# Two graph-attention layers on 8 cores: the second layer's work on chunks 2 to 14 placed in the chunk that follows, its last rows tile by tile, and unused matmuls in two waits of the end

## Chip, cores and metric

The kernel runs on the 8 cores of one Trainium2 chip, one program without any exchange between the cores. The metric is the device time in microseconds (us) of the slowest core. A granted clock of 1.00 in a profile is TensorE at 2.4 GHz, 0.5 is 1.2 GHz; a stretch in between holds both levels.

## What is computed

There are 8192 nodes with 128 features, and an adjacency of 8192 x 8192 int32, of which each core needs the 8192 x 1024 part that belongs to its own 1024 nodes for the second layer, and all of it for the first.

```python
def layer0(x, adj):                       # scores depend on the neighbour alone
    h = tanh(x @ W0 + b0); e = (h @ a0)[:, 0]
    w = where(adj > 0, exp(e - rowmax), 0)
    return (w / w.sum(1)) @ (x @ W0)

def layer1(x, adj):                       # scores depend on both ends
    h = x @ W1
    e = leaky_relu((h @ a1[:D])[:, None] + (h @ a1[D:])[None, :], 0.01)
    return elu(softmax(where(adj > 0, e, -1e12), axis=1) @ h)

x = layernorm(x + layer0(x, adj))
x = layernorm(x + layer1(x, adj))
```

## The kernel before

**Blocks and chunks.** Every core makes the first layer for all 8192 nodes, in 16 chunks c of 512 nodes. A chunk's adjacency comes in 16 blocks b of 1 MB (128 partitions x 2048 int32), so there are 256 blocks n = 16 c + b. SP's queue loads block n into one of four slots of `raw` (L376); the slot is free once VectorE (DVE) has made a mask of block n-4 (`make_mask`, L915: greater than zero, times a weight, to bf16, in one of three `masks` buffers). TensorE (PE) adds each mask to the chunk's sums with 32 matmuls (`add_block`, L479). Mask n waits until PE has used mask n-3.

**Between two chunks** the sums become node features: `stage_sums` (ScalarE, ACT), `norm` and `center` (DVE), `turn_x1` (PE transposes), `store_x1` (ACT), `project` (PE, L520 and L523), `store_h` (ACT), and `ed_shift` (DVE, L979 on), which raises the largest score so far.

**The second layer** takes the neighbours a chunk at a time, in 8 steps s for the core's own 1024 nodes (two halves of four). `rows1_c` and `rows1_d` weight the chunk's rows (DVE, L1000 to L1012). For each step DVE makes a mask (`mask_c`, L1042, 128x512), GpSimd (POOL) makes its complement in the adjacency (`mask_d`, L1209), and PE adds 16 matmuls (`add_step`, L550). After four steps a half's sums are in PSUM, and `flush` (DVE, L1058, four instructions) adds them to `acc`. Three waits join the engines: `mask_c` of step s waits until PE has done step s-4 (from chunk 14 on it has buffers of its own and doesn't); `flush` of a half waits for its last step; the first step of a half (`begin_steps`) waits for the flush of the half before it, since both use the same banks.

**The order** on each in-order engine is written out by tables: an entry gives the block, counted from the start of the following chunk, after which a part stands. Of the three numbers in the first tables, the first is the usual one, the second is chunk 0's and the third is chunk 14's. `due` and `due_steps` look them up:

```python
for n in range(BLOCKS):
    make_mask(n)            # DVE; add_block(n) on PE
    ...
    for c, s in due_steps(n, STEPS_VEC, FIRST_VEC, STEPS_VEC, LATE_VEC):
        mask_c(c, s)        # add_step(c, s) on PE by STEPS_PE, mask_d(c, s) on POOL
    for c, half in due_steps(n, FLUSH_VEC, FIRST_FLUSH, FLUSH_VEC, LATE_FLUSH):
        flush(c, half)
```

An entry over 15 lies in the chunk after the following one. So the usual chunk's steps stand behind blocks 13 to 15 of the following chunk and 0 to 5 (DVE) or 7 (PE) of the next, and its flushes behind blocks 3 and 8 of that one.

**The end.** After block 255 chunk 15 goes through the same parts without anything beside it: `norm_last`, `center`, `turn_x1`, `project`, `ed_shift`, the rows, then `last_half` twice on PE (L582), then ELU, residual and the last layernorm, in two halves that alternate between DVE (`ends_...`) and ACT (`finish`, `apply`).

Of the kernel before, what the change touches and what calls it, by code (L numbers as in the profile page):

```python
# [58 lines left out]
FIRST_VEC, FIRST_PE, FIRST_FLUSH = (15, 16, 17, 18, 24, 25, 26, 27), (16, 17, 18, 19, 25, 26, 27, 28), (21, 30)  # L59
LATE_VEC, LATE_PE, LATE_FLUSH = (7, 7, 8, 9, 10, 10, 11, 12), (9, 9, 10, 11, 11, 12, 12, 13), (12, 14)  # L60
# [25 lines left out]
def gat_kernel(nc, x, xT, adj, W0, b0, a0, W1, W1T, a1, out):  # L86
# [8 lines left out]
    def due(n, at):  # L95


        usual, first, late = at if isinstance(at, tuple) else (at, at, at)
        for c in range(max(n // B - 2, 0), C - 1):
            if n == (c + 1) * B + {0: first, C - 2: late}.get(c, usual):  # L100
                return c
        return None

    def due_steps(n, *times):
# [17 lines left out]
    with ExitStack() as ctx:  # L122
# [269 lines left out]
        def _(pe):  # L392
# [226 lines left out]
        def _(act):  # L619
# [632 lines left out]
```

## Time and profile before

| | us |
|---|---|
| median of 3 runs | 920.51 (919.36 to 921.09) |
| the profiled execution | 917.4 |
| its span, core 4 (the slowest) | 915.6 |
| spans of cores 0 to 7 | 914.6, 901.7, 909.9, 915.2, 915.6, 906.6, 901.3, 912.9 |
| PE busy / DVE busy / POOL busy, core 4 | 737.5 / 676.0 / 220.4 |
| read from HBM, core 4 | 277.02 MB |

A row of the timeline gives start, duration, engine, line, operation and tiles, the number of instructions merged, and in brackets the idle time of the engine before it with what ended it. A timeline's durations overlap a little: from the start of one row to the start of the next is what an instruction costs a busy engine.

### The profile page before, as it was taken

How to read it: one execution, taken by the hardware profiler on the slowest of the kernel's cores; microseconds unless marked ns; L12 is line 12 of the kernel's file. 1: busy time of each engine (PE TensorE's matmuls, PEld its weight loads, DVE VectorE, ACT ScalarE, POOL GpSimd, SP SyncE). 2: the span in 40 equal slices, each digit the busy share in tenths (PEclk: the TensorE clock that was granted, in tenths of full speed). 3: DMA queues.
4: the chain of work that ended last, by engine and by line, in shares of the span. 5: the costliest groups of instructions: out<-in, count | busy, mean ns of one | idle time of the engine just before them, and what ended most of it. 6: DMA issues, size and time to landing. Idle time of an engine off the chain costs nothing.

```text
span 915.6 us, 24131 instructions; the slowest of 8 cores (901.3 to 915.6 us)
## 1 busy us (share of the span) xinstructions
PE 737.5 (81%) x10738; PEld 691.3 (75%) x10738; DVE 676.0 (74%) x1276; ACT 178.0 (19%) x385; POOL 220.4 (24%) x127
## 2 busy tenths in 40 slices
PE   6977969888878787879878788888878787978853
PEld 2676868778878787879778787888878786977843
DVE  0499768886768778676768778686868767689766
ACT  3679961001001010101001010100101010101034
POOL 0000003321323323032322323132422402234400
PEclk9999999999989999999999899999979999999977
DMA  8979999999999999999999999999998999998400
GB/s 249 334 254 309 335 339 344 323 336 310 323 337 298 340 318 339 324 338 331 338 348 315 339 312 335 328 335 316 332 349 292 336 315 337 329 332 316 181 1 24
DMA packets 44376, 279.11 MB, mean 305 GB/s; under 512 B 5232, under 2 KB 6640, under 8 KB 11760
## 3 DMA queue, kind: packets, MB, share of 16 engines
q1 hardware_dynamic: 43552, 277.43, 90.3%
q8 instruction: 84, 1.38, 0.6%
q10 hardware_dynamic: 720, 0.13, 0.1%
q14 instruction: 20, 0.16, 0.1%
HBM read 277.02 MB, written 0.52 MB: 303 GB/s over the span
## 4 chain that ended last, share of the span: by engine, by line
DMA 36%; DVE 29%; PE 28%; issue 4%; ACT 2%; DVEq 0%; SPq 0%; ACTq 0%
DMA raw<-adj 35%; PE psum L479 15%; DVE masks L915 14%; PE psum L550 6%; DVE late L1058 3%; PE psum L398 2%; DVE y L947 2%; DVE stats L927 2%; PE psum L520 2%; PE psum L523 1%; ACT own L666 1%; PE psum L514 1%; DVE own L1042 1%; DVE rows L920 1%; DMA own<-xT 1%
## 5 line engine op out<-in xcount | busy, mean ns | idle before, releaser
L479 PE MATMUL psum<-rows,masks 128*128 128x129 f16 (+1 forms) x8192 | 539.8, 226 | 141.4 <-DVE masks L915 128.5
L479 PEld LDWEIGHTS psum<-rows,masks 128*128 128x128 bf16 x8192 | 509.2, 101 | 161.8 <-DVE masks L915 154.2
L915 DVE TENSOR_SCALAR masks<-raw,wg 128x2048 bf16<-128x2048 int32 (+1 forms) x250 | 335.9, 1355 | 104.3 <-DMA raw<-adj 94.7
L1209 POOL TENSOR_TENSOR late<-own,late 128x512 bf16<-128x512 fp8e4 x112 | 204.3, 1833 | 630.6 <-DVE late L1042 630.6
L550 PE MATMUL psum<-late 128*128 128x129 f16 x1792 | 125.3, 223 | 1.4 <-POOL late L1209 1.4
L550 PEld LDWEIGHTS psum<-late 128*128 128x128 bf16 x1792 | 112.9, 99 | 2.2 <-POOL late L1209 1.6
L1058 DVE SCALAR_TENSOR_TENSOR late<-late,factors,psum 128x387 f32<-128x387 f32 (+1 forms) x112 | 46.1, 474 | 76.3 <-PE psum L550 76.3
L1042 DVE SCALAR_TENSOR_TENSOR late<-es_bc,neg_ed,own 128x512 bf16<-128x512 f32 x112 | 90.7, 810 | 0.0
L666 ACT ACTIVATE own<-masks 128x2048 fp8e4<-128x2048 bf16 x32 | 60.0, 1899 | 4.9 <-DVE masks L915 4.9
L687 ACT ACTIVATE log_var<-mv,eps 128x4 f32<-128x4 f32 x18 | 5.3, 297 | 218.0 <-DVE mv L930 218.0
L678 ACT ACTIVATE staged<-psum 128x258 f32<-128x258 f32 (+1 forms) x30 | 11.3, 384 | 150.9 <-PE psum L479 150.9
L1012 DVE SCALAR_TENSOR_TENSOR late<-h,weights,late 128x128 f16<-128x128 f32 x128 | 35.2, 345 | 0.6
L725 ACT ACTIVATE weights<-h,biases 128x4 f32<-128x4 f32 x32 | 7.8, 292 | 131.2 <-issue 119.9
L708 ACT ACTIVATE h<-psum 128x260 f32<-128x260 f32 x32 | 10.6, 384 | 97.2 <-PE psum L523 97.2
L699 ACT ACTIVATE x1T<-psum 128x512 f32<-128x512 f32 x15 | 9.0, 597 | 88.0 <-PE psum L514 88.0
L398 PE MATMUL psum<-own,W_sb 128*128 128x512 f32 x32 | 19.0, 739 | 7.4 <-DMA own<-xT 7.4
L523 PEld LDWEIGHTS psum<-W_sb,x1T 128*128 128x128 f32 x128 | 17.7, 200 | 8.2 <-issue 8.2
L733 ACT ACTIVATE late<-h,weights 128x128 f16<-128x128 f32 x64 | 20.5, 391 | 0.5
L398 PEld LDWEIGHTS psum<-own,W_sb 128*128 128x128 f32 x32 | 6.8, 231 | 18.0 <-issue 14.2
L520 PE MATMUL psum<-x1T,W_sb 128*128 128x512 f32 x32 | 18.2, 651 | 0.7 <-ACT x1T L701 0.7
L523 PE MATMUL psum<-W_sb,x1T 128*128 128x130 f32 x128 | 17.8, 284 | 0.0
L947 DVE SCALAR_TENSOR_TENSOR y<-staged,rden,x_in 128x128 f32<-128x128 f32 x60 | 17.1, 348 | 0.5
(133 smaller groups left out, 375.3 us busy)
## 6 DMA issues: line engine op xcount, KB each, us to landing
raw<-adj SPq DMA_DIRECT2D x242, 1024.0 KB, 10.6
late<-adj SPq DMA_DIRECT2D x10, 1024.0 KB, 13.2
own<-xT SPq DMA_DIRECT2D x16, 256.0 KB, 8.6
x_in<-x SPq DMA_DIRECT2D x16, 256.0 KB, 10.9
raw<-adj SPq DMA_DIRECT2D x8, 256.0 KB, 4.6
masks<-adj SPq DMA_DIRECT2D x1, 1024.0 KB, 11.1
rows<-adj SPq DMA_DIRECT2D x1, 1024.0 KB, 14.1
out<-masks SPq DMA_DIRECT2D x1, 256.0 KB, 2.3
```

The source lines that it names most:

```text
L398: nc.tensor.matmul(psum[:, q % GROUP], W0_sb[:], xT_sb[:, q * CW:(q + 1) * CW], start=True, stop=True).then_inc(hidden_ready, 1)
L479: last = nc.tensor.matmul(psum[:, sum_bank(c, half), pair * DE:pair * DE + width], mask[:, t * CW + i * P:t * CW + (i + 1) * P], rows[:, b ...
L520: nc.tensor.matmul(psum[:, ed_bank(c)], W1_sb[:, D + 1:DE].to_broadcast([P, P]), x1T[:], start=True, stop=True).then_inc(ed_spread, 1)
L523: last = nc.tensor.matmul(psum[:, (BANK_A, BANK_B)[t // 2], (t % 2) * DE:(t % 2 + 1) * DE], x1T[:, t * P:(t + 1) * P], W1_sb[:], start=Tru ...
L550: last = nc.tensor.matmul(step_place(c, half, kind, i), mask[:, i * P:(i + 1) * P], rows1[:, c % 2, t, kind, part, 0:DW], start=(t == 0 an ...
L666: nc.scalar.activation(own[:, c, b * GROUP:(b + 1) * GROUP].rearrange("p t w -> p (t w)"), masks[:, n % MASKS], ACT.Sign, saturate=False). ...
L915: nc.vector.tensor_scalar(masks[:, n % MASKS, part], raw_block(n)[:, part], 0.0, mask_w[:, b:b + 1], ALU.is_gt, ALU.mult).then_inc(masks_r ...
L947: last = nc.vector.scalar_tensor_tensor(out=y[:, t], in0=sums(t), scalar=rden[:, t:t + 1], in1=x_in[:, c % 2, t], op0=ALU.mult, op1=ALU.add)
L1012: last = nc.vector.scalar_tensor_tensor(out=rows1[:, c % 2, t, kind, 1, 0:D], in0=h[:, t, 0:D], scalar=weights1[:, c % 2, kind, t:t + 1], ...
L1042: nc.vector.scalar_tensor_tensor(out=mask1(c, s, 0), in0=es_bc[:, half], scalar=neg_ed[:, c % 2, t:t + 1], in1=own[:, half, c * CT + t], o ...
L1058: steps.did(nc.vector.scalar_tensor_tensor(out=to, in0=to, scalar=factors[:, c % 2, kind:kind + 1], in1=of, op0=ALU.mult, op1=ALU.add))
L1209: nc.gpsimd.tensor_tensor(mask1(c, s, 1), own[:, half, c * CT + t], mask1(c, s, 0), ALU.subtract).then_inc(mask_d_ready, 1)
```

## The change

Every chunk from 2 to 14 gets the same times, all inside the following chunk: steps behind blocks 6 to 11 on DVE, 8 to 13 on PE, flushes behind 12 and 15. Chunks 0 and 1 have their own numbers. The three numbers are now those of chunk 0, chunk 1 and all others. At the end, PE may start on a tile of rows when that tile is there, `ends_shift` stands behind the rows, the weighting of the second half stands ahead of the ELU of the first, and PE gets 14 and 12 matmuls of 512 columns whose result nobody reads.

```diff
-NORM, CENTER, TURN_X1, PROJECT, STORE_H = (3, 3, 2), (4, 4, 3), (4, 4, 3), (6, 6, 4), (7, 7, 4)
-ED_SHIFT, ROWS1_C, ROWS1_D = (11, 12, 5), (12, 15, 6), (12, 15, 7)
-STEPS_VEC, STEPS_PE, FLUSH_VEC = (13, 14, 15, 16, 17, 18, 20, 21), (14, 15, 16, 17, 20, 21, 22, 23), (19, 24)
...
-LATE_VEC, LATE_PE, LATE_FLUSH = (7, 7, 8, 9, 10, 10, 11, 12), (9, 9, 10, 11, 11, 12, 12, 13), (12, 14)
+WARM = 14, 12
+NORM, CENTER, TURN_X1, PROJECT, STORE_H = (3, 3, 1), (4, 4, 2), (4, 4, 2), (6, 6, 3), (7, 7, 3)
+ED_SHIFT, ROWS1_C, ROWS1_D = (12, 11, 4), (15, 12, 5), (15, 12, 6)
+STEPS_VEC = (15, 16, 17, 18, 24, 25, 26, 27), (13, 14, 15, 16, 17, 18, 19, 20), (6, 6, 7, 8, 8, 9, 10, 11)
+STEPS_PE = (16, 17, 18, 19, 25, 26, 27, 28), (14, 15, 16, 17, 18, 19, 20, 21), (8, 8, 9, 10, 10, 11, 12, 13)
+FLUSH_VEC = (21, 30), (18, 22), (12, 15)
...
+            def keep_clock(matmuls):
+                for _ in range(matmuls):
+                    nc.tensor.matmul(psum[:, sum_bank(LAST - 1, 1)], rows[:, 0, 0, 0:P], rows[:, 0:2, :, 0:P],
+                                     start=True, stop=True, skip_group_check=True)
...
+            keep_clock(WARM[0])
             turn_x1(LAST)
             project(LAST)
+            keep_clock(WARM[1])
             last_half(0)
...
-                for t in range(CT):
-                    steps.did(nc.vector.tensor_scalar(rows1[:, c % 2, t, 0, 0, 0:D], h[:, t, 0:D],
-                                                      weights1[:, c % 2, 0, t:t + 1], None, ALU.mult))
-                steps.settle()
-                low1(c, 0)
+                for t in range(CT + 1):
+                    if t < CT:
+                        steps.did(nc.vector.tensor_scalar(rows1[:, c % 2, t, 0, 0, 0:D], h[:, t, 0:D],
+                                                          weights1[:, c % 2, 0, t:t + 1], None, ALU.mult))
+                    if t >= 1:
+                        dve.wait_ge(vec_steps, steps.n - (t < CT))
+                        low1(c, t - 1, 0).then_inc(rows_c_ready, 1)
...
-            ends_shift()
             mask_c(LAST, 0)
             rows1_c(LAST)
+            ends_shift()
...
-            ends_elu(0)
             ends_add(1, 1)
             ends_weights(1)
+            ends_elu(0)
             ends_shift_out(0)
```

On ACT the end's order becomes weigh(0), weigh(1), root(0), apply(0), root(1), apply(1); before it was weigh, root and apply of the first half, then of the second.

On PE, in chunk 14 (the steps are those of chunk 13; x224 is seven blocks of 32), before, from the fourth step of the first half on:

```order
L550 MATMUL psum<-late 128x129 x16
L479 MATMUL psum<-rows,masks 128x129 x96
L514 MATMUL psum<-ident,y 128x128 x4
L550 MATMUL psum<-late 128x129 x16
L479 MATMUL psum<-rows,masks 128x129 x32
L550 MATMUL psum<-late 128x129 x16
L479 MATMUL psum<-rows,masks 128x129 x32
L520 MATMUL psum<-x1T,W_sb 128x512
L523 MATMUL psum<-W_sb,x1T 128x130 x4
L550 MATMUL psum<-late 128x129 x16
L479 MATMUL psum<-rows,masks 128x129 x32
```

Now, from block 3 of a chunk on (L480 is the block, L551 the step):

```order
L480 MATMUL psum<-rows,masks 128x129 x32
L521 MATMUL psum<-x1T,W_sb 128x512
L524 MATMUL psum<-W_sb,x1T 128x130 x4
L480 MATMUL psum<-rows,masks 128x129 x160
L551 MATMUL psum<-late 128x129 x32
L480 MATMUL psum<-rows,masks 128x129 x32
L551 MATMUL psum<-late 128x129 x16
L480 MATMUL psum<-rows,masks 128x129 x32
L551 MATMUL psum<-late 128x129 x32
L480 MATMUL psum<-rows,masks 128x129 x32
```

The three blocks between the two halves are gone: the fourth step of the first half and the first of the second now stand together (the last L551 x32), both behind block 10.

On DVE, the same place now, from block 6 of a chunk (L927 is a block's mask, L1056 a step's mask, L1074 the flush of the first half, behind block 12):

```order
L927 TENSOR_SCALAR masks<-raw,wg 128x2048
L1025 SCALAR_TENSOR_TENSOR late<-h,weights,late 128x128 x4
L1056 SCALAR_TENSOR_TENSOR late<-es_bc,neg_ed,own 128x512 x2
L927 TENSOR_SCALAR masks<-raw,wg 128x2048
L1056 SCALAR_TENSOR_TENSOR late<-es_bc,neg_ed,own 128x512
L927 TENSOR_SCALAR masks<-raw,wg 128x2048
L1056 SCALAR_TENSOR_TENSOR late<-es_bc,neg_ed,own 128x512 x2
L927 TENSOR_SCALAR masks<-raw,wg 128x2048
```

Before, each of these step masks stood alone, behind blocks 13, 14 and 15 of the chunk before and 0, 1, 2, 4 and 5 of this one, and blocks 6 to 12 had none. Now two pairs stand together (behind 6 and 8).

At the end on DVE, before, from the second half's first addition on (L1094 adds, L1102 and L1104 weigh, L1125 to L930 are `ends_elu`):

```order
L1094 SCALAR_TENSOR_TENSOR late<-psum,al_be,late 128x129 x4
L1125 SCALAR_TENSOR_TENSOR x_own<-masks,x_own 128x512
L1129 SCALAR_TENSOR_TENSOR masks<-masks,x_own 128x512
L927 BN_STATS stats<-masks 128x6 x4
L930 BN_AGGR mv<-stats 128x2 x4
L1094 SCALAR_TENSOR_TENSOR late<-psum,al_be,late 128x129 x4
L1102 TENSOR_SCALAR ends<-late 128x4
```

Now both additions (x8) and the weights stand ahead of the first ELU:

```order
L1111 SCALAR_TENSOR_TENSOR late<-psum,al_be,late 128x129 x8
L1119 TENSOR_SCALAR ends<-late 128x4
L1121 RECIPROCAL ends<-ends 128x4
L1142 SCALAR_TENSOR_TENSOR x1_own<-masks,x1_own 128x512
L1146 SCALAR_TENSOR_TENSOR masks<-masks,x1_own 128x512
L939 BN_STATS stats<-masks 128x6 x4
```

So the second half's weights reach ACT while DVE works on the first half's ELU.

## Rows read from the trace of the kernel before

**Rows 1.** Busy time by stretch, core 4: busy us, granted clock, DMA share, GB/s.

```profile
400.00:700.00 300.00, 247.81 (x3745) 238.22 (x3742) 226.40 (x412) 26.73 (x94) 81.53 (x44) 0.94 0.98 329
410.00:413.20 3.20, 1.48 (x14) 1.48 (x15) 2.98 (x7) 0.00 (x0) 0.00 (x0) 0.70 1.02 353
872.20:882.60 10.40, 4.92 (x15) 3.19 (x14) 5.09 (x23) 1.19 (x4) 0.00 (x0) 0.67 0.00 0
```

**Rows 2.** The page's costliest groups: count, busy, mean ns, idle before and releaser.

```profile
L1058 DVE SCALAR_TENSOR_TENSOR late<-late,factors,psum 128x387 f32<-128x387 f32 (+1 forms) x112 | 46.1, 474 | 76.3 <-PE psum L550 76.3
```

**Rows 3.** Timeline of DVE in chunk 7, core 4.

```profile
405.75 0.16 DVE L941 TENSOR_SCALAR den<-staged 128x4 f32<-128x4 f32 x1
...
408.54 1.63 DVE L1058 SCALAR_TENSOR_TENSOR late<-late,factors,psum 128x387 f32<-128x387 f32 x4
410.38 1.28 DVE L915 TENSOR_SCALAR masks<-raw,wg 128x2048 bf16<-128x2048 int32 x1 [0.22 <-DVE late L1058]
...
432.20 0.68 DVE L979 TENSOR_REDUCE ed_top<-psum 128x1 f32<-128x512 f32 x1
...
433.84 1.28 DVE L915 TENSOR_SCALAR masks<-raw,wg 128x2048 bf16<-128x2048 int32 x1
435.04 0.18 DVE L1000 CAST late<-weights 128x8 f16<-128x8 f32 x1
...
438.35 1.28 DVE L915 TENSOR_SCALAR masks<-raw,wg 128x2048 bf16<-128x2048 int32 x1
439.54 0.75 DVE L1042 SCALAR_TENSOR_TENSOR late<-es_bc,neg_ed,own 128x512 bf16<-128x512 f32 x1
```

**Rows 4.** Timeline of PE in the same chunk, core 4.

```profile
411.73 3.40 PE L479 MATMUL psum<-rows,masks 128*128 128x129 f16 x32 [3.79 <-DVE masks L915]
414.96 0.60 PE L514 MATMUL psum<-ident,y 128*128 128x128 f32 x4
415.40 1.09 PE L550 MATMUL psum<-late 128*128 128x129 f16 x16
416.33 2.03 PE L479 MATMUL psum<-rows,masks 128*128 128x129 f16 x32
418.20 1.09 PE L550 MATMUL psum<-late 128*128 128x129 f16 x16
...
420.99 1.07 PE L520 MATMUL psum<-x1T,W_sb 128*128 128x512 f32 x2
421.90 1.06 PE L523 MATMUL psum<-W_sb,x1T 128*128 128x130 f32 x8
```

**Rows 5.** Timeline of DVE, core 4: blocks 48, 54, 246, and two step masks of chunk 14.

```profile
185.30 1.84 DVE L915 TENSOR_SCALAR masks<-raw,wg 128x2048 bf16<-128x2048 int32 x1 [0.41 <-DMA raw<-adj]
...
205.30 3.32 DVE L915 TENSOR_SCALAR masks<-raw,wg 128x2048 bf16<-128x2048 int32 x2
...
834.16 1.28 DVE L915 TENSOR_SCALAR masks<-raw,wg 128x2048 bf16<-128x2048 int32 x1
...
849.76 2.25 DVE L1042 SCALAR_TENSOR_TENSOR own<-es_bc,neg_ed,own 128x512 bf16<-128x512 f32 x2
```

**Rows 6.** Timeline of POOL, core 4, chunk 15: the complement mask made meanwhile.

```profile
848.73 2.07 POOL L1209 TENSOR_TENSOR own<-own 128x512 bf16<-128x512 fp8e4 x1 [0.63 <-DVE own L1042]
```

**Rows 7.** Timeline of PE, core 4, chunk 15 and the end.

```profile
860.04 1.09 PE L550 MATMUL psum<-late,own 128*128 128x129 f16 x16 [2.96 <-DVEq L1061]
...
876.88 1.12 PE L514 MATMUL psum<-ident,y 128*128 128x128 f32 x4 [4.67 <-DVE y L936]
878.68 2.07 PE L520 MATMUL psum<-x1T,W_sb 128*128 128x512 f32 x2 [0.69 <-ACT x1T L701]
880.54 1.93 PE L523 MATMUL psum<-W_sb,x1T 128*128 128x130 f32 x8
```

**Rows 8.** Timeline of DVE, core 4, the second half's ELU and last layernorm.

```profile
908.42 0.69 DVE L1125 SCALAR_TENSOR_TENSOR x_own<-masks,x_own 128x512 f32<-128x512 f32 x1 [2.88 <-ACT masks L784]
...
911.76 0.16 DVE L1138 SCALAR_TENSOR_TENSOR ends<-mv,rstd 128x4 f32<-128x4 f32 x1 [0.60 <-ACT rstd L689]
```

More of the change, by code:

```diff
@@ L95, in due, with due_steps @@
     def due(n, at):
-        usual, first, late = at if isinstance(at, tuple) else (at, at, at)
         for c in range(max(n // B - 2, 0), C - 1):
-            if n == (c + 1) * B + {0: first, C - 2: late}.get(c, usual):
+            if n == (c + 1) * B + (at[min(c, 2)] if isinstance(at, tuple) else at):
                 return c
         return None
-    def due_steps(n, *times):
+    def due_steps(n, times):
         found = []
         for c in range(max(n // B - 3, 0), min(n // B, C - 1)):
-            at = times[{0: 1, C - 3: 2, C - 2: 3}.get(c, 0)]
+            at = times[min(c, 2)]
             found += [(c, s) for s in range(len(at)) if n == (c + 1) * B + at[s]]
@@ L319, in gat_kernel @@
         exp1_done = sem("exp1_done")
+        factors_ready = sem("factors_ready")
         high1_ready = sem("high1_ready")
@@ L607, in _ @@
                         part(c)
-                for c, s in due_steps(n, STEPS_PE, FIRST_PE, STEPS_PE, LATE_PE):
+                for c, s in due_steps(n, STEPS_PE):
                     add_step(c, s)
+            keep_clock(WARM[0])
             turn_x1(LAST)
             project(LAST)
+            keep_clock(WARM[1])
             last_half(0)
@@ L726, in rows1_high @@
                                                 bias=biases[:, c % 2, kind:kind + 1], scale=(1.0, SLOPE)[kind])
+                last.then_inc(exp1_done, 1)
                 if c >= 1:
@@ L729, in rows1_high @@
                         last = nc.scalar.activation(factors[:, c % 2, n:n + 1], biases[:, c % 2, 2:3], ACT.Exp, scale=scale)
-                last.then_inc(exp1_done, 1)
+                    last.then_inc(factors_ready, 1)
                 act.wait_ge(exp1_done, c + 1)
@@ L776, in _, with weigh @@
                 nc.scalar.activation(elu[:, i], h_mean, ACT.Copy, scale=lone[:, i:i + 1]).then_inc(lone_scaled, 1)
-            def finish(half):
+            def weigh(half):
                 tiles = slice(half * CT, (half + 1) * CT)
@@ L796, in apply @@
                 last.then_inc(ready, 1)
-            finish(0)
+            weigh(0)
+            weigh(1)
+            root(C + 1, slice(0, CT))
             apply(0, range(0, CT), out_ready[0])
-            finish(1)
+            root(C + 2, slice(CT, OT))
             apply(1, range(*OUT_TILES[1]), out_ready[1])
@@ L1154, in _ @@
                         part(c)
-                for c, s in due_steps(n, STEPS_VEC, FIRST_VEC, STEPS_VEC, LATE_VEC):
+                for c, s in due_steps(n, STEPS_VEC):
                     mask_c(c, s)
-                for c, half in due_steps(n, FLUSH_VEC, FIRST_FLUSH, FLUSH_VEC, LATE_FLUSH):
+                for c, half in due_steps(n, FLUSH_VEC):
                     flush(c, half)
@@ L1211, in _ @@
             for n in range(BLOCKS):
-                for c, s in due_steps(n, STEPS_VEC, FIRST_VEC, STEPS_VEC, LATE_VEC):
+                for c, s in due_steps(n, STEPS_VEC):
                     mask_d(c, s)
```

22 lines of the change are left out of this document (12 added, 10 removed).

## The prediction, made before the changed kernel ran

> **What bounds the kernel now.** I read the busy time by stretch first. From 400 to 700 us the DMA engines are busy 0.98 of the time at 329 GB/s, while PE has 248 of 300 us and DVE 226 [rows 1]: the adjacency from HBM sets the pace. A chunk is 16 blocks of 1 MB and 256 KB of x, 17.04 MB in bytes, and takes 51.8 us at 329 GB/s, or 50.8 if the missing 0.02 came back. The real pace over twelve chunks, from the mask of block 54 at 205.30 to that of block 246 at 834.16, is 628.9 / 12 = 52.4 us [rows 5]. Then the largest wait of a busy engine for another: DVE waits 76.3 us for PE ahead of its flushes [rows 2]. In this schedule that waiting is mostly slack, since DMA runs on. Last the end: after block 255 nothing comes from DMA, and each wait there is on the path.
>
> What an instruction costs a busy engine is read from start to start. DVE [rows 3]: a block's mask 1.20 us (433.84 to 435.04), a step's mask 0.67 (0.75 less the overlap of 0.08 that the block's mask shows, 1.28 against 1.20), a flush 1.84 (408.54 to 410.38), norm 2.79 (405.75 to 408.54), `ed_shift` 1.64 (432.20 to 433.84), both parts of the rows 3.31 (435.04 to 438.35), of which I put 2.25 on `rows1_c`. PE at the full clock [rows 4]: a block 1.87 (416.33 to 418.20), a step 0.93, the transposes 0.44, L520 1.07. Handing over costs some 0.1 us from DVE to PE (mask ends 411.66, PE starts 411.73) and 0.2 after a flush [rows 3, 4]; I take 0.2 for PE to DVE too.
>
> **The change, first the schedule.** Work is neither added nor removed for chunks 2 to 14, only moved. What matters is that the new places make a ring of waits that closes once a chunk, and that has a length of its own.
>
> Part A, from the start of `ed_shift` on DVE to the end of the first half's flush. DVE goes without a wait through `ed_shift` 1.64, mask 5 1.20, rows 3.31, mask 6 1.20, two step masks 1.34, mask 7 1.20, a step mask 0.67 and mask 8 1.28: 11.84. The fifth step mask (behind block 8) waits for PE's first step, which stands behind the same block 8: 0.1 + 1.87 + 0.93 + 0.2 = 3.1, in which the fourth step mask is hidden. Then 0.67 and mask 9 1.28, and the seventh step mask waits for PE's third step, behind block 9: again 3.1. The eighth waits for the fourth step, behind block 10: 1.87 + 0.93 = 2.8 after the seventh. Then 0.67, mask 12 1.20, flush 1.84. From mask 8: 3.1 + 1.95 + 3.1 + 2.8 + 3.71 = 14.66. A = 26.5.
>
> Part B, from that flush to the next `ed_shift`. PE's fifth step stands behind block 10 but waits for a flush behind block 12, so PE stands still for 0.2 + 0.67 + 1.20 + 1.84 = 3.9 us or more, and then has four steps and three blocks to do until the eighth step: 3.72 + 5.61 = 9.33. DVE's second flush (behind block 15) waits for it: 0.2 + 1.84. Then masks 0 and 1 2.40, norm 2.79, mask 2 1.28: 17.84. PE: 0.1 + block 2 1.87, transposes 0.44, block 3 1.87, L520 1.07, 0.1: B = 23.3. ACT's parts lie beside these.
>
> A + B = 49.8 us, under the DMA's 51.8, if nothing disturbs it. Two things do. One: DVE and POOL hinder each other. Two step masks back to back took 2.25 us and not 0.75 + 0.67 = 1.42 while POOL made a complement [rows 5, 6]: 0.83 each time. Of the eight complements of a chunk those behind the fourth to the seventh fall mostly into DVE's waits or its flush; I count two on the path, 1.7 us (bounds one and three, 0.8 to 2.5). Two: after a stall of 3.79 us PE's next block took 3.40 against 2.03 us, with a granted clock of 0.70 in that stretch [rows 1, 4]: 1.4 us. The stall is now about 4 us or more at the flush, in every chunk. In chunk 15, where PE's wait for the same flush is one block shorter, it was 2.96 us and the step after it ran at full speed (1.09) [rows 7]. So 1.4, with bounds of zero and twice that (2.8). Sum: 49.8 + 1.7 + 1.4 = **52.9 us a chunk** (50.6 to 55.1). That is longer than DMA needs, so DMA would wait for free slots, and all cores would step at this pace. Cost: 12 x (52.9 - 52.4) = **+6.0 us**.
>
> **Chunk 3** (blocks 48 to 63) has chunk 1's last four steps and all eight of chunk 2. Mask 48 ended at 187.1 and mask 54 started at 205.30, 18.2 later [rows 5]. Before mask 54 there now also stand `ed_shift` 1.64 and `rows1_c` 2.25, which were behind blocks 59 and 60, and the wait for PE's projection, some 0.8: 4.7. Chunk 1's second flush (1.84) then stands behind block 54; it covers complements of 0.8 to 1.2, net 0.7. **+5.4** (zero if DMA's slots swallow it).
>
> **The tail** from mask 246 to PE's last block takes 872.2 - 834.2 = 38.0 us now, the end being 876.88 less the idle 4.67 [rows 5, 7]. Chunk 13's last flush and step mask leave it (-2.5); one more block stands behind the flush (+1.9) and the clock falls (+1.4). **+0.8**.
>
> **The end.** PE idles 4.67 us ahead of the last transposes, the granted clock of 872 to 883 is 0.67, and transposes, L520 and L523 take 1.12, 2.07 and 1.93 against 0.60, 1.07 and 1.06 in mid-kernel [rows 1, 4, 7]. The 14 unused matmuls have 512 columns in f16, which the trace doesn't show. By columns from L479 (32 x 129 in 1.87) each is 0.23, together 3.2: they fit into 4.67. At the lower clock (3.40 / 32 for 129 columns) they are 5.9, 1.2 too late; at L520's f32 time 15. The nearest row is L479's (same type, and PE comes from dense work). Gain 0.52 + 1.00 + 0.87 = **-2.4**. The 12 others lie in the wait for the rows; they and the rows tile by tile bring PE forward where DVE doesn't wait for it. `ends_shift` is only moved. The order of the halves: DVE's wait of 2.88 for ACT's weighting goes, and in its place DVE waits for the first half's root (0.60 as in the second half, and 0.2 for the shift) [rows 8]: **-2.1**.
>
> One rule speaks against a part of this. The Trainium skill (TensorE: Matmul & The Clock Gate, Part 4) says that transposes do not get the full clock, as they don't count as work. The four transposes at 414.96 took 0.60 us and those at 876.88 1.12 [rows 4, 7], so this trace contradicts it; by the rule the gain would be 0.5 us less.
>
> Sum: 6.0 + 5.4 + 0.8 - 2.4 - 2.1 = +7.7. On the profiled 917.4 that is 925.1; the median of the runs lies 3.1 above that execution, so **928.2 us**, 0.8% slower. Beside the ring the terms come to +1.7, so the sum turns at a ring of 52.3 us.
>
> **Rivals.** (1) DMA stays the bound: contention and clock cost the ring under a microsecond together, and it runs at 51.8 or less. For it: A + B bare is 49.8, and the wait of 76.3 us at the flushes [rows 2] is resolved, so DMA's small gaps may go. Against it: both surcharges are in the trace where the same neighbours occur. Price: 12 x (51.8 - 52.4) + 1.7 = -5.5, 915; with the DMA share at 1.00 (50.8) -17.5, 903. (2) The ring is longer: three complements on the path and the lower clock for twice as long, 55.1: 12 x 2.7 + 1.7 = +34, 955. It needs PE to fall again between blocks 6 and 8, where it idles up to 2.4 us behind two step masks and a hindered mask. (3) The ring as forecast, but the unused matmuls don't do their work: the clock falls again before L520, or they run at the lower one and come 1.2 late. +2.4 to +3.6, 931 to 932.
>
> **How the numbers follow.** Chances: forecast 0.53, (1) 0.27, (2) 0.08, (3) 0.12. The range 908 to 942 takes a ring of 51.2 to 54.1 (12 x -1.2 + 1.7 = -12.7, and +22.1, on 920.5); most of (1) lies inside, (2) and the best of (1) outside. The forecast's own range is 922 to 940. By more than 0.2% (1.8 us, about what a measurement of this kernel can tell): faster 0.28, within 0.2% 0.09, slower 0.63.
>
> **What would show it.** Block masks of the same number 52.9 us apart from chunk to chunk, equal on all eight cores; DMA share in 400 to 700 under 0.98 and DVE's wait for DMA gone; PE idle over 4 us ahead of the fifth step with a granted clock under 1.00 behind it; DVE idle ahead of the fifth and seventh step mask; step masks of 1.5 us. At the end transposes of 0.6, L520 of 1.1, no wait of 2.9 for ACT. The prediction is wrong if DVE still waits for `raw`, if PE restarts at full clock, or if POOL works only while DVE stands.

## The result and the profile after

The changed kernel takes **933.24 us** (median of 4 runs, 932.22 to 933.27) against 920.80 (919.36 to 923.60) for the kernel before on the same chip: ratio 1.0129 [1.0104, 1.0154], 1.3% slower. The forecast was 928.2 with a range of 908 to 942. The profiled execution took 933.23 us and its span is 931.4, against 915.6 before.

The spans of the cores come first. Before, they lay between 901 and 916 us; now they lie between 924.4 and 931.4, which speaks for a pace that every core makes by itself.

The stretch of [rows 1] again, core 0 (in all fences on PE, DVE and POOL: as in the rows ahead). The DMA share fell from 0.98 to 0.96 and the rate from 329 to 319 GB/s. The other two are stretches of chunk 7, which come up below.

```profile
400.00:700.00 300.00, 243.50 (x3713) 234.60 (x3709) 220.75 (x407) 26.87 (x96) 89.42 (x41) 0.95 0.96 319
...
438.30:442.80 4.50, 4.35 (x48) 4.35 (x49) 2.80 (x3) 0.00 (x0) 3.13 (x2) 0.63 1.02 325
449.50:454.00 4.50, 4.43 (x50) 4.46 (x51) 1.29 (x1) 0.00 (x0) 0.00 (x0) 0.62 1.00 326
```

The list of waits says who waits for whom now: in total, times, longest.

```profile
DVE masks L927 <- PE psum L480: 69.4, 39, 4.2
PE psum L551 <- DVEq L1077: 54.0, 14, 4.7
DVE late L1056 <- PE psum L551: 47.6, 36, 4.2
...
DVE ed_top L991 <- PE psum L521: 28.0, 14, 3.5
DVE masks L927 <- DMA raw<-adj: 20.2, 16, 2.5
```

Before, DVE waited for DMA 88 times, 94.7 us in all, and for PE at the flushes 76.3 [rows 2]. Now it waits for DMA 16 times, and the other rows are the ring: DVE for PE at the step masks and at `ed_shift`, and PE for DVE's flush at the fifth step (14 times, once a chunk). The chain that ended last agrees: DMA held 36% of it before and holds 8% now.

**Where the 15.8 us of span went.** Masks of block 48, 54 and 246 on DVE, core 0, against [rows 5]:

```profile
184.25 1.31 DVE L927 TENSOR_SCALAR masks<-raw,wg 128x2048 bf16<-128x2048 int32 x1 [0.95 <-DMA raw<-adj]
...
208.42 1.28 DVE L927 TENSOR_SCALAR masks<-raw,wg 128x2048 bf16<-128x2048 int32 x1
...
853.64 1.29 DVE L927 TENSOR_SCALAR masks<-raw,wg 128x2048 bf16<-128x2048 int32 x1
```

| stretch | before | after | change | forecast |
|---|---|---|---|---|
| start to mask 54 | 205.30 | 208.42 | +3.1 | +5.4 |
| twelve chunks, mask 54 to 246 | 628.9 (52.4 each) | 645.2 (53.8 each) | +16.4 | +6.0 (52.9 each) |
| mask 246 to PE's last block | 38.1 | 37.1 | -1.0 | +0.8 |
| from there to the end of the span | 43.4 | 40.7 | -2.7 | -4.5 |
| sum | | | +15.8 | +7.7 |

**Chunk 7 on DVE**, from `ed_shift` to the second flush:

```profile
420.35 0.69 DVE L991 TENSOR_REDUCE ed_top<-psum 128x1 f32<-128x512 f32 x1 [1.94 <-PE psum L521]
...
430.79 1.28 DVE L927 TENSOR_SCALAR masks<-raw,wg 128x2048 bf16<-128x2048 int32 x1
431.99 0.74 DVE L1056 SCALAR_TENSOR_TENSOR late<-es_bc,neg_ed,own 128x512 bf16<-128x512 f32 x1
435.14 1.21 DVE L1056 SCALAR_TENSOR_TENSOR late<-es_bc,neg_ed,own 128x512 bf16<-128x512 f32 x1 [2.41 <-PE psum L551]
436.28 2.12 DVE L927 TENSOR_SCALAR masks<-raw,wg 128x2048 bf16<-128x2048 int32 x1
438.31 1.58 DVE L1056 SCALAR_TENSOR_TENSOR late<-es_bc,neg_ed,own 128x512 bf16<-128x512 f32 x1
...
443.04 0.75 DVE L1056 SCALAR_TENSOR_TENSOR late<-es_bc,neg_ed,own 128x512 bf16<-128x512 f32 x1 [1.95 <-PE psum L551]
...
445.84 0.75 DVE L1056 SCALAR_TENSOR_TENSOR late<-es_bc,neg_ed,own 128x512 bf16<-128x512 f32 x1 [0.85 <-PE psum L551]
...
449.58 1.29 DVE L927 TENSOR_SCALAR masks<-raw,wg 128x2048 bf16<-128x2048 int32 x1 [0.22 <-DVE late L1074]
...
460.66 1.66 DVE L1074 SCALAR_TENSOR_TENSOR late<-late,factors,psum 128x387 f32<-128x387 f32 x4 [2.37 <-PE psum L551]
```

**And on PE**, from block 9 to the sixth step:

```profile
438.45 2.83 PE L480 MATMUL psum<-rows,masks 128*128 128x129 f16 x32 [2.42 <-DVE masks L927]
441.07 1.93 PE L551 MATMUL psum<-late 128*128 128x129 f16 x16
442.81 2.07 PE L480 MATMUL psum<-rows,masks 128*128 128x129 f16 x32
...
449.57 1.81 PE L551 MATMUL psum<-late 128*128 128x129 f16 x16 [3.77 <-DVEq L1077]
451.18 2.92 PE L480 MATMUL psum<-rows,masks 128*128 128x129 f16 x32
453.94 1.09 PE L551 MATMUL psum<-late 128*128 128x129 f16 x16
```

The fifth step mask starts at 435.14, 3.15 after the mask of block 8 ended at 431.99: the wait for PE's first step, forecast as 3.1. Then it and mask 9 are hindered by POOL (1.21 and 2.12 instead of 0.75 and 1.28), and mask 9 comes so late that PE idles 2.42 us. Its clock falls: block 9 takes 2.83 in place of 2.03 and the step 1.93 in place of 1.09, with a granted clock of 0.63 in that stretch. This second fall was not in the forecast. The fall behind the flush was: PE idles 3.77, and the clock is 0.62 behind it.

**Chunk 7 is not every chunk.** From mask to mask, the twelve chunks of core 0 take 56.6, 54.0, 53.5, 52.9, 54.0, 53.6, 52.5, 54.0, 53.8, 52.6, 54.0 and 53.8 us. Behind the first, three forms take turns. In the chunks of 54.0 the clock falls twice, as above. In those of 53.5 to 53.8 it holds ahead of the flush, mostly after the same idle of 2.42 us, but stays down for longer behind the flush. In those of 52.5 to 52.9 it falls once, behind the flush, and comes back as soon as in chunk 7. In chunk 8, which takes 53.6, block 9 and the block behind the fifth step (3.67 us against 2.92 in chunk 7):

```profile
492.45 2.05 PE L480 MATMUL psum<-rows,masks 128*128 128x129 f16 x32 [2.42 <-DVE masks L927]
...
503.97 3.67 PE L480 MATMUL psum<-rows,masks 128*128 128x129 f16 x32
```

The other seven cores show the same three forms.

**The end**, PE from the last block on, core 0, beside [rows 7]:

```profile
890.74 3.18 PE L594 MATMUL psum<-rows 128*128 128x512 f16 x14
895.57 0.66 PE L515 MATMUL psum<-ident,y 128*128 128x128 f32 x4 [1.65 <-DVE y L948]
896.91 2.07 PE L521 MATMUL psum<-x1T,W_sb 128*128 128x512 f32 x2 [0.69 <-ACT x1T L711]
898.78 1.77 PE L524 MATMUL psum<-W_sb,x1T 128*128 128x130 f32 x8
```

Granted clock in the two stretches behind the unused matmuls:

```profile
893.90:896.90 3.00, 0.68 (x5) 0.42 (x4) 1.12 (x4) 1.03 (x3) 0.00 (x0) 0.99 0.00 0
896.90:900.40 3.50, 3.48 (x11) 2.44 (x12) 1.26 (x5) 0.00 (x0) 0.00 (x0) 0.52 0.00 0
```

The 14 matmuls cost 3.18 us, 0.23 each as priced, and the transposes fell from 1.12 to 0.66. But L521 has the same 2.07 as before: the clock was at 2.4 GHz for the transposes and at 1.2 GHz for L521.

### The profile page after: what moved, and what is told of

Same layout as the page of the kernel before. It is cut to its first block, busy times and chain, and to the rows that moved or that the text cites. A ratio compares the mean times of both kernels' runs of the same rounds, so it can differ in the third digit from the quotient of the medians.

```text
span 931.4 us, 24218 instructions; the slowest of 8 cores (924.4 to 931.4 us)
## 1 busy us (share of the span) xinstructions
PE 743.9 (80%) x10764; PEld 695.1 (75%) x10764; DVE 679.1 (73%) x1276; ACT 176.7 (19%) x385; POOL 249.7 (27%) x127
## 4 chain that ended last, share of the span: by engine, by line
PE 44%; DVE 38%; DMA 8%; issue 7%; ACT 2%; DVEq 0%; SPq 0%; ACTq 0%
PE psum L480 28%; DVE masks L927 17%; PE psum L551 10%; DMA raw<-adj 7%; DVE late L1025 3%; DVE late L1074 3%; DVE late L1056 2%; DVE y L959 2%; PE psum L399 2%; DVE stats L939 2%; PE psum L521 2%; DVE late L1017 1%; DVE ed_top L991 1%; DVE rows L932 1%; PE psum L417 1%
## 5 line engine op out<-in xcount | busy, mean ns | idle before, releaser
L480 PE MATMUL psum<-rows,masks 128*128 128x129 f16 (+1 forms) x8192 | 535.5, 225 | 107.7 <-DVE masks L927 95.3
L480 PEld LDWEIGHTS psum<-rows,masks 128*128 128x128 bf16 x8192 | 507.8, 101 | 125.8 <-DVE masks L927 119.7
L927 DVE TENSOR_SCALAR masks<-raw,wg 128x2048 bf16<-128x2048 int32 (+1 forms) x250 | 326.3, 1315 | 94.4 <-PE psum L480 69.4
L1226 POOL TENSOR_TENSOR late<-own,late 128x512 bf16<-128x512 fp8e4 x112 | 230.3, 2073 | 590.1 <-DVE late L1056 590.1
L551 PE MATMUL psum<-late 128*128 128x129 f16 x1792 | 133.1, 233 | 49.5 <-DVEq L1077 49.2
L551 PEld LDWEIGHTS psum<-late 128*128 128x128 bf16 x1792 | 119.5, 104 | 51.9 <-POOL late L1226 51.6
L1056 DVE SCALAR_TENSOR_TENSOR late<-es_bc,neg_ed,own 128x512 bf16<-128x512 f32 x112 | 105.7, 953 | 48.5 <-PE psum L551 47.6
L1074 DVE SCALAR_TENSOR_TENSOR late<-late,factors,psum 128x387 f32<-128x387 f32 (+1 forms) x112 | 46.4, 476 | 30.4 <-PE psum L551 30.4
L1025 DVE SCALAR_TENSOR_TENSOR late<-h,weights,late 128x128 f16<-128x128 f32 x128 | 38.8, 347 | 0.0
L991 DVE TENSOR_REDUCE ed_top<-psum 128x1 f32<-128x512 f32 x15 | 10.4, 691 | 28.0 <-PE psum L521 28.0
L1226 POOL TENSOR_TENSOR own<-own 128x512 bf16<-128x512 fp8e4 x8 | 18.6, 2359 | 34.8 <-DVE own L1056 34.8
L524 PEld LDWEIGHTS psum<-W_sb,x1T 128*128 128x128 f32 x128 | 17.7, 199 | 8.2 <-issue 8.2
L718 ACT ACTIVATE h<-psum 128x260 f32<-128x260 f32 x32 | 10.6, 384 | 51.5 <-PE psum L524 51.5
L521 PE MATMUL psum<-x1T,W_sb 128*128 128x512 f32 x32 | 18.2, 651 | 0.7 <-ACT x1T L711 0.7
L524 PE MATMUL psum<-W_sb,x1T 128*128 128x130 f32 x128 | 17.6, 283 | 0.0
```

Source lines behind the costliest of these rows:

```text
L480: last = nc.tensor.matmul(psum[:, sum_bank(c, half), pair * DE:pair * DE + width], mask[:, t * CW + i * P:t * CW + (i + 1) * P], rows[:, b ...
L521: nc.tensor.matmul(psum[:, ed_bank(c)], W1_sb[:, D + 1:DE].to_broadcast([P, P]), x1T[:], start=True, stop=True).then_inc(ed_spread, 1)
L524: last = nc.tensor.matmul(psum[:, (BANK_A, BANK_B)[t // 2], (t % 2) * DE:(t % 2 + 1) * DE], x1T[:, t * P:(t + 1) * P], W1_sb[:], start=Tru ...
L551: last = nc.tensor.matmul(step_place(c, half, kind, i), mask[:, i * P:(i + 1) * P], rows1[:, c % 2, t, kind, part, 0:DW], start=(t == 0 an ...
L927: nc.vector.tensor_scalar(masks[:, n % MASKS, part], raw_block(n)[:, part], 0.0, mask_w[:, b:b + 1], ALU.is_gt, ALU.mult).then_inc(masks_r ...
L1025: return nc.vector.scalar_tensor_tensor(out=rows1[:, c % 2, t, kind, 1, 0:D], in0=h[:, t, 0:D], scalar=weights1[:, c % 2, kind, t:t + 1], ...
```

## The experiments

Kernels of one group ran on one chip, beside the kernel before. Its median was 915.17 us in the first group, 918.05 in the second and 922.53 in the third, so ratios are compared, not times. "Ring" is the mean of twelve chunks, mask 54 to mask 246, on the slowest core of the profile.

### First group: which part, and which place in the ring

**The end alone**: the tables of before, the end of after.

```diff
-    (tables of after)
+    NORM, CENTER, ..., LATE_VEC, LATE_PE, LATE_FLUSH as before
     WARM = 14, 12
```

> The schedule of before with the end of the changed kernel (rows tile by tile, order of the halves, unused matmuls). Theory (the loss is the ring of waits between DVE and PE in each chunk, the end gains 2.8 us in the trace): 920.8 - 2.8 = 918. Rival (the end costs, for instance because the unused matmuls hold something up): above 921.

Ratio 0.9940 [0.9916, 0.9964], ring 52.2. The end by itself makes the kernel 0.6% faster, a little more than expected.

**The schedule alone**: the tables of after, the end of before (no unused matmuls, all rows before PE starts, `ends_shift` ahead, old order of halves).

```diff
-WARM = 14, 12
-            keep_clock(WARM[0])
-            keep_clock(WARM[1])
     (and the other lines of the end as before)
```

> The new tables with the end of before. Theory (ring): 933.2 + 2.8 = 936, masks 54 and 246 12 x 53.8 us apart. Rival (the loss lies in the end or in how both go together): 925 or less.

Ratio 1.0228 [1.0201, 1.0254], ring 53.9; 936.5 us, as expected. On this chip the schedule costs 2.3% and the end gives 0.6% back. The loss is all the schedule's. Its ring (53.86) is that of the changed kernel on another chip (53.77), while the kernel before went from 920.8 to 915.2 between the two: here the kernel that waits for its own ring did not share in what the other chip gave to the one that waits for DMA. So a ratio of the changed kernel can't be carried from its chip to this one: here it would be nearer 931.6 us (an estimate: the schedule's 936.5 less the 4.9 that the end alone gave), a ratio of 1.018.

**The second half's steps behind the flush on PE.** If the ring is the cause, the fifth step must not stand in front of blocks 11 and 12 waiting for a flush that stands behind mask 12.

```diff
-STEPS_PE = ..., (8, 8, 9, 10, 10, 11, 12, 13)
+STEPS_PE = ..., (8, 8, 9, 10, 12, 12, 13, 14)
```

> Changed kernel, but from chunk 2 on PE's steps of the second half stand behind blocks 12, 12, 13, 14 and not 10, 11, 12, 13, so that PE does blocks 11 and 12 while it would wait for the flush behind mask 12. Theory (ring): after the flush PE has 2 blocks and 4 steps to the eighth step, 7.5 us and not 9.3 (-1.9), and idles under 2 us there, so the clock holds (-1.6): the ring is 50.3, under DMA's pace; 12 x (51.8 - 53.8) = -24, 909. Rival (it is DVE's waits for the steps and POOL's hindrance ahead of the flush that make it slow): 933, unchanged. Rival (only the lower clock): -1.6 x 12 = -19, 914.

Ratio **0.9783** [0.9748, 0.9817], 896.4 us: by the ratios 3.4% below the changed kernel, by the estimate for this chip 3.8%, by four numbers. The theory was right in its direction, but its 909 was too high: it took 51.8 for DMA's pace, and the ring is 51.3. DVE waits for DMA again (59 times, 65.1 us in all). The stretch 400 to 700 of its slowest core:

```profile
400.00:700.00 300.00, 246.22 (x3832) 234.66 (x3830) 236.84 (x415) 26.09 (x94) 96.99 (x48) 0.98 1.00 335
```

DMA is the bound again, with a share of 1.00: below the ring lies the pace of DMA, and it is better than before's (the end alone, with the tables of before, has 52.2 on this chip). That this is because DVE no longer stands 76.3 us at the flushes [rows 2] is likely, but no run tests it: it still waits 27.0 us there. PE's wait for the flush is 1.8 us in all (49.5 in the page of the changed kernel). That is near the better end of the first rival (50.8 at a share of 1.00), brought about by another edit.

**The other wait of the ring.** The fifth to eighth step masks one block later, so that DVE need not wait for PE's step.

```diff
-STEPS_VEC = ..., (6, 6, 7, 8, 8, 9, 10, 11)
+STEPS_VEC = ..., (6, 6, 7, 8, 9, 10, 11, 12)
```

> Changed kernel, but from chunk 2 on the step masks five to eight stand behind blocks 9, 10, 11, 12 and not 8, 9, 10, 11, one block after the PE step they wait for. Theory (ring): from mask 8 to the flush's end DVE took 17.5 us with three waits; without waits 4 x 1.20 + 4 x 0.67 + 1.84 = 9.3, with three hindered instructions 11.8: the ring falls below DMA's pace, about 909. Rival (what binds is PE's part behind the flush, which this leaves alone, and DVE's wait moves to the flush): 928 or more.

Ratio 1.0135 [1.0090, 1.0179], ring 53.2, 927.0 us: the rival's "928 or more" and not the theory's 909. The waits went, and little was gained: 0.7 us a chunk against the schedule alone (53.9), 0.5% by the estimate of 931.6. DVE in chunk 7 of this kernel:

```profile
432.15 2.13 DVE L927 TENSOR_SCALAR masks<-raw,wg 128x2048 bf16<-128x2048 int32 x1 [0.97 <-DMA raw<-adj]
434.21 1.58 DVE L1056 SCALAR_TENSOR_TENSOR late<-es_bc,neg_ed,own 128x512 bf16<-128x512 f32 x1
435.72 2.12 DVE L927 TENSOR_SCALAR masks<-raw,wg 128x2048 bf16<-128x2048 int32 x1
437.76 1.58 DVE L1056 SCALAR_TENSOR_TENSOR late<-es_bc,neg_ed,own 128x512 bf16<-128x512 f32 x1
...
441.96 1.27 DVE L927 TENSOR_SCALAR masks<-raw,wg 128x2048 bf16<-128x2048 int32 x1
443.16 1.58 DVE L1056 SCALAR_TENSOR_TENSOR late<-es_bc,neg_ed,own 128x512 bf16<-128x512 f32 x1
```

The three waits of the changed kernel here (2.41, 1.95 and 0.85: 5.2 us) are gone. In their place DVE works without a pause beside POOL, and four step masks take 1.58 instead of 0.75, two block masks 2.12 instead of 1.28: 5.0 us of hindrance where the changed kernel has 2.1, and 0.97 for DMA. From mask 8 to the end of the flush it is 17.3 us after 18.8, where the theory had 11.8: it left out the start of the stretch and counted three hindered instructions, and there are six. PE, which still stands at the fifth step for the flush, idles 5.65 us there and runs at the lower clock behind it:

```profile
446.52 1.89 PE L551 MATMUL psum<-late 128*128 128x129 f16 x16 [5.65 <-DVEq L1077]
```

So of the ring's two knots it is PE's wait for the flush that matters: with it moved the ring is 51.3, with the other moved 53.2.

### Second group: what makes the ring longer than its bare length

**Both moves together**: the edits of the last two.

> Both moves together: PE's second half of steps behind blocks 12, 12, 13, 14 and the step masks five to eight behind 9, 10, 11, 12. Theory (with the first move alone DMA sets the pace again, at a DMA share of 1.00): the same as that kernel, within 0.3%. Rival (a rest of the ring still binds there): 0.5% or more under it.

Ratio 0.9767 [0.9730, 0.9803], ring 51.0 (50.7 to 51.0 on the eight cores), DMA share 1.00 at 338 GB/s. As with the first of them alone: once DMA is the bound, the step masks' wait costs nothing.

**POOL out of the way.** The complement is made for 32 of 512 columns; the rest of the branch of negative scores is left out.

```diff
-nc.gpsimd.tensor_tensor(mask1(c, s, 1), own[...], mask1(c, s, 0), ALU.subtract)
+nc.gpsimd.tensor_tensor(mask1(c, s, 1)[:, 0:32], own[..., 0:32], mask1(c, s, 0)[:, 0:32], ALU.subtract)
```

> Changed kernel, but POOL computes only 32 of the 512 columns of each complement mask; the rest of the second layer's below-zero branch is left out. Theory (POOL hinders two instructions of DVE on the ring, 1.3 us, and that lengthens PE's idle ahead of block 9 to 2.4 us, where its clock falls, 1.5 us): the ring goes from 53.8 to 51.0, about DMA's pace; 12 x -2.5 = -30, 903 to 908. Rival (POOL's hindrance lies in DVE's waits and not on the ring): 930 or more.

Ratio 0.9824 [0.9787, 0.9861], ring 51.5 (51.0 was expected). Nothing of the order was changed. DVE behind mask 8 (the row at 422.42):

```profile
422.42 1.28 DVE L927 TENSOR_SCALAR masks<-raw,wg 128x2048 bf16<-128x2048 int32 x1
...
426.77 0.75 DVE L1056 SCALAR_TENSOR_TENSOR late<-es_bc,neg_ed,own 128x512 bf16<-128x512 f32 x1 [2.41 <-PE psum L551]
...
438.33 1.29 DVE L927 TENSOR_SCALAR masks<-raw,wg 128x2048 bf16<-128x2048 int32 x1 [0.22 <-DVE late L1074]
```

PE at the same place:

```profile
428.78 2.04 PE L480 MATMUL psum<-rows,masks 128*128 128x129 f16 x32 [1.12 <-DVE masks L927]
```

From the start of mask 8 to the end of the flush (438.33 - 422.42) it is 15.91 us. The forecast's bare sum for it is 1.28 + 14.66 = 15.94; the changed kernel takes 449.58 - 430.79 = 18.79. PE idles 1.12 instead of 2.42 ahead of block 9, and block 9 takes 2.04: no second fall. So the 2.9 us are the hindrance and what it sets off: 1.3 of delay for mask 9 (0.46 + 0.84), and 1.6 for a clock that falls because mask 9 is late (from the start of block 9 to the start of block 10 the changed kernel takes 442.81 - 438.45 = 4.36, where 1.87 + 0.93 = 2.80 is the full speed). PE does not wait for a complement here in either kernel, so a complement that comes sooner is not what helps.

From its third chunk on this kernel takes 51.1 us in nearly every chunk, on all eight cores, with one fall of the clock, behind the flush. In 3 of the 96 chunks of the eight cores the clock did not fall at all, and these take 49.5 us: the bare ring. The last chunk of core 0 is one:

```profile
771.00:820.50 49.50, 40.55 (x655) 39.06 (x654) 36.59 (x71) 4.48 (x16) 9.87 (x8) 1.00 0.99 344
```

**PE kept at work.** Unused matmuls of 512 columns in a bank that is free there: 8 behind the second step, 14 ahead of the fifth. POOL works in full.

```diff
+                    if 2 <= c and s == CT:
+                        fill(14)
                     add_step(c, s)
+                    if 2 <= c and s == 1:
+                        fill(8)
```

> Changed kernel with unused matmuls of 512 columns in two waits of PE in chunks 2 to 14: 8 behind the second step (1.8 us, in an idle of 2.4), 14 ahead of the fifth (3.1 us, in an idle of 3.8). Theory (the two falls of the clock are worth 1.5 and 1.6 us of the ring in a chunk where both come): ring 53.8 - 2.5 = 51.3, 12 x -2.3 = -28, 905 to 912. Rival (the ring's length is that of its instructions, and the clock comes back soon enough): 930.

Ratio 0.9887 [0.9856, 0.9919], ring 51.4. In 400 to 700 the granted clock is 1.00:

```profile
400.00:700.00 300.00, 264.91 (x3938) 239.15 (x3936) 233.37 (x415) 26.87 (x96) 102.92 (x48) 1.00 0.99 334
```

The two stalls in chunk 7 of this kernel:

```profile
427.28 1.89 PE L611 MATMUL psum<-rows 128*128 128x512 f16 x8
429.86 2.05 PE L480 MATMUL psum<-rows,masks 128*128 128x129 f16 x32 [0.70 <-DVE masks L937]
...
435.48 3.18 PE L611 MATMUL psum<-rows 128*128 128x512 f16 x14
439.69 1.09 PE L551 MATMUL psum<-late 128*128 128x129 f16 x16 [1.04 <-DVEq L1087]
```

More work for PE (265 us busy for 244) makes the kernel faster, because nothing behind a stall runs at the lower clock. Behind its first chunk (53.7) this kernel too takes 51.1 us in nearly every chunk on all eight cores. A chunk of its slowest core:

```profile
621.31:672.43 51.12, 45.33 (x677) 41.05 (x676) 39.37 (x72) 4.48 (x16) 17.15 (x8) 1.00 0.99 335
```

So the ring can be added up from chunks that were seen: 49.5 bare; 51.1 with the hindrance and no fall (+1.6); 51.1 with one fall and no hindrance (+1.6); 52.5 to 52.9 in the changed kernel's chunks with both, where 49.5 + 1.6 + 1.6 is 52.7; and 53.5 to 54.0 where the clock falls twice or stays down for longer. With either taken away the ring still sets the pace, as equal chunks on all cores show, though it is by then within 0.5 us of DMA's.

### Third group: the end, on the schedule with both moves

There the end is on the path and the ring isn't. The length of the end (from PE's last block to the end of the span) is read on all eight cores, with the duration of L521:

| kernel | ratio | end, us | L521, us |
|---|---|---|---|
| before (its own profile) | 1 | 43.3 to 43.8 | 2.07 on all |
| changed kernel | 1.0129 | 39.0 to 40.8 | 1.12 on one, 1.25 on one, 1.75 to 2.07 on six |
| both moves, again | 0.9773 [0.9747, 0.9798] | 39.0 on six, 40.7 on two | 1.12 on six, 2.0 on two |
| clock held | **0.9747** [0.9719, 0.9774] | 39.0 to 39.4 | 1.12 on all |
| no unused matmuls | 0.9780 [0.9755, 0.9805] | 40.8 to 41.7 | 2.07 on all |
| old order of halves | 0.9794 [0.9768, 0.9821] | 41.3 to 41.6 on seven, 43.0 on one | 1.12 on seven, 1.92 on one |

**Both moves, again**, on the chip of the others, as the measure for them:

> Both moves together once more, as the base of the three that follow: 0.977 of before.

**Clock held**: six more unused matmuls ahead of the transposes and three between them and L521.

```diff
-WARM = 14, 12
+WARM = 20, 12
...
             turn_x1(LAST)
+            keep_clock(3)
             project(LAST)
```

> Both moves, and at the end 20 unused matmuls ahead of the transposes (4.5 us of the 4.8) and 3 between them and the projection (0.7). Theory (the clock falls on some cores in the two short idles around the transposes, L521 taking 1.1 to 2.1 us): all eight cores show 1.1, up to 1.9 us off the slowest core, 0 to 0.2% faster than the base. Rival (the fall doesn't come from those idles): some cores still show over 1.5.

PE of its slowest core: the idle is down to 0.35, the three matmuls fill ACT's copy, and L521 takes 1.12.

```profile
863.66 0.66 PE L515 MATMUL psum<-ident,y 128*128 128x128 f32 x4 [0.35 <-DVE y L949]
864.16 0.81 PE L594 MATMUL psum<-rows 128*128 128x512 f16 x3
865.01 1.12 PE L521 MATMUL psum<-x1T,W_sb 128*128 128x512 f32 x2
```

**No unused matmuls**:

```diff
-WARM = 14, 12
+WARM = 0, 0
```

> Both moves, without the unused matmuls. Theory: transposes, L521 and L524 at the lower clock on all cores, the forecast's 2.4 us against cores that held it and 0.5 against those that didn't: 1 to 2.4 us slower than the base. Rival (they give nothing on the slowest core): within 0.1%.

On its slowest core PE idles 4.67 us ahead of the transposes, as before, and they take 1.11.

**Old order of halves**:

```diff
             weigh(0)
-            weigh(1)
             root(C + 1, slice(0, CT))
             ...
+            weigh(1)
...
+            ends_elu(0)
             ends_add(1, 1)
             ends_weights(1)
-            ends_elu(0)
```

> Both moves, with the halves of the end in the order of before. Theory (DVE's wait of 2.9 us for ACT comes back, the wait of 0.8 goes): 2.1 us slower than the base, 0.2%. Rival (the wait moves elsewhere, since the ACT part of the second half is late): under 1 us.

The wait of [rows 8] is back in it:

```profile
893.75 0.69 DVE L1142 SCALAR_TENSOR_TENSOR x_own<-masks,x_own 128x512 f32<-128x512 f32 x1 [2.88 <-ACT masks L795]
```

The medians stand in the expected order (clock held 898.2, both moves 900.0, no unused matmuls 901.7, old halves 902.8), and are near what was expected, but the intervals of neighbours overlap; what settles the end is its length by core. The unused matmuls are worth 2.2 us (2.3 if both ends are read from the last block) where the clock holds (41.2 mean without them, 39.0 with), and the halves 2.3 (41.3 against 39.0 on cores with the same L521). Together with before's 43.4 that leaves 38.9, which is what the forecast of -4.5 came to. On the slowest core of the changed kernel 1.6 of it was lost again, as L521 and L524 ran at the lower clock. The version with the clock held beats both kernels: 2.5% faster than the kernel before, and by the ratios 3.8% faster than the changed one.

## Why the prediction was right, and where it missed

**The bound moved from DMA to the ring: right.** The signs named for it are there: equal cores, a DMA share under 0.98, DVE's wait for `raw` mostly gone, step masks of 1.58, PE idle 3.77 ahead of the fifth step. Moving the fifth step behind the flush undoes the loss. The first rival, DMA staying the bound, is out, but it was close: with either the hindrance or the clock's falls taken away, the ring is 51.4 to 51.5. Two signs were weaker than named: DVE still waits 20.2 us for `raw`, and PE's idle ahead of the fifth step is 3.77 in some chunks and 4.06 in others.

**The bare ring of 49.8: right where it can be read.** Part A's piece from mask 8 on is 15.91 without POOL, against 15.94 worked out from rows of the kernel before. The whole of it was seen in three chunks of the kernel with small complements: 49.5.

**The surcharges: sized right, but one fall too few, and this is where most of the miss lies.** The step "1.7 us for POOL's hindrance plus 1.4 for one fall of the clock" gave 52.9. Measured, the hindrance is 1.6 and a fall 1.6, and the chunks in which the clock falls once take 52.5 to 52.9. But in eight of the eleven chunks behind the first it is down a second time or for twice as long: 53.5 to 54.0. In chunk 7, of 54.0, part A is 449.58 - 420.35 = 29.2, that is 26.5 + 1.3 + 1.6 less 0.2, where 28.2 was forecast; part B is 474.35 - 449.58 = 24.8 (the next `ed_shift` starts at 474.35), as forecast (23.3 + 1.4 = 24.7). What the sum missed is that one surcharge calls the other: hindrance makes mask 9 late, PE's idle grows from 1.12 to 2.42, and there the clock can fall. Without POOL's hindrance no chunk from the third on had a second fall. The second rival named both forms (the clock down twice as long, and a fall "between blocks 6 and 8"; it came ahead of block 9), but its 55.1 was too long, as it also took three complements for the path. The other part of the miss is the first chunk behind mask 54, which takes 56.6: 3.7 over the forecast, and the other eleven together 6.8, which makes the 10.4.

**Chunk 3: the sum of one stretch right, partly by luck.** From the end of mask 48 (185.5) to mask 54 (208.42) it is 22.9 us; 18.2 + 4.7 was the forecast. But the parts were larger than priced: DVE's wait for the projection was 1.20 and not 0.8, `rows1_c` 3.0 and not 2.25. Less waiting for DMA (1.1 us where the kernel before had 2.4 there) made up for it. Mask 48 itself ended 1.6 earlier than before, which no term held. The 0.7 for the flush behind block 54 can't be in this stretch, as it stands behind mask 54: it belongs to the long first chunk. So +3.1 for +5.4.

**The tail: sign wrong.** +0.8 forecast, -1.0 measured. The part up to PE's fifth step fell by 3.4 us (860.04 - 834.16 = 25.9 before, 876.15 - 853.64 = 22.5 now), where -2.5 was forecast. The flush of chunk 13 left it, as said (1.9), but its last step mask stood ahead of mask 246 already (at 833.50). What was left out is `rows1_c` of chunk 14: it moved from behind mask 246 to ahead of it, 3.2 us, just as that of chunk 2 was counted in ahead of mask 54. POOL's hindrance, also left out, took 1.7 back. The part behind it grew by 2.4, where 3.3 was forecast: one more block 1.9 and the clock 1.6, less waits of PE for masks that went (0.7 for the last block's).

**The end: the halves right, the unused matmuls half right.** -2.3 against -2.1 for the halves. For the matmuls -2.2 against -2.4 where they work, but on six of eight cores, the slowest among them, the third rival came true in the part after the transposes ("the clock falls again before L520"), at 1.6 us rather than 2.4. (L524 ran at the lower clock on seven.) The end gave -2.7 in the profiled span, not -4.5. The Trainium skill (TensorE: Matmul & The Clock Gate, Part 4) holds that transposes don't get the full clock; with 0.66 us at a granted clock of 0.99 after the unused matmuls and 1.11 without them, these runs contradict it again: they run at the clock that PE has. The other half of that rule, that they don't count as work, is not tested here. The clock fell behind them on most cores of the changed kernel, and the run that held it closed the idles on both sides.

**The median.** 3.1 us were added because the runs before lay that much above their profiled execution. Now the median and the profiled execution are the same (933.24 and 933.23), so the addition had no ground, and it went the right way by luck. Against profiled time the miss is 8.1 us (925.1 forecast), and this addition hides 3.1 of it.

## What to carry to other kernels

When work is packed into fewer blocks, walk around each closed ring of waits between in-order engines once and compare its length with the pace of the bound; here 49.8 bare against 51.8 looked safe and was not, since two surcharges of 1.6 us each (a shared engine's hindrance, a clock that falls behind a stall) come on top, and the first makes a stall long enough for the second to come twice. A step that waits for a flush belongs behind the block behind which the flush stands, on its own engine: here four numbers in a table were worth 3.4%. Price surcharges together, and ask of each whether it lengthens a stall in which another can start. Where PE had to stand still, unused matmuls in the stall paid for themselves here. And when a part is moved across a mark between two stretches, take it out of the one as well as into the other.

## What the hardware showed that was not expected

- **A hindered pair slows both ways.** Beside DVE's masks POOL's complement takes 2.07 us, beside the flush 1.10; DVE's step mask takes 1.58 for 0.75 and a block mask 2.12 for 1.28. With 32 of 512 columns DVE's masks keep 0.75 and 1.28 (the complement itself still takes 1.22 beside them, and 0.24 at its shortest). The flush, which reads PSUM, keeps its 1.66. The Trainium skill (SBUF — State Buffer, "Who interferes with whom") calls the port that the two share an exclusive lock, so that the later one blocks fully. Most of these rows agree with it. In the kernel with masks one later the complement at 442.12 starts 0.16 us into a block mask (441.96), which keeps its 1.27. The complement takes 2.08 instead of 1.10, and the step mask behind (443.16) takes 0.83 more: each waits for what stands ahead of it. In chunk 7 of the changed kernel the step mask at 435.14 comes into a complement that had been running for 0.43 us, and loses only 0.46. But the one that waits does not always come next: the first complement of that chunk takes 5.26 us while DVE does five masks beside it, none of them delayed. POOL in the kernel with masks one later, with and without DVE's masks beside it:

```profile
442.12 2.08 POOL L1226 TENSOR_TENSOR late<-own,late 128x512 bf16<-128x512 fp8e4 x1 [0.63 <-DVE late L1056]
444.82 1.10 POOL L1226 TENSOR_TENSOR late<-own,late 128x512 bf16<-128x512 fp8e4 x1 [0.63 <-DVE late L1056]
```

- **The same idle, another clock.** Idles of 1.65 and 0.69 around transposes of 0.66 leave L521 at 1.12 us on some cores and at 2.0 on others, in one execution of one kernel. With 0.35 all eight hold the clock; with 4.67 none does. In mid-kernel an idle of 2.42 brought it down in about one chunk of three of the changed kernel and left it up in the others; in the kernel with both moves one of 1.91 brought it down once (a block of 3.21 behind it); one of 1.12 did not. Whether it falls in between can't be told from the idle alone, and a forecast of one value there is a forecast of a mean.
- **DMA's own pace is better than the kernel before showed**: 51.0 to 51.3 us a chunk at a share of 1.00 and 335 to 338 GB/s, against 52.4 with a share of 0.98. (On one chip: 51.3 against the 52.2 of the end alone.) By bytes at 329 GB/s 51.8 had been taken.
